# First attention joined to the gated network without a block boundary, and the last network's loop written out among the retention's last elements

## The chip, the cores and the metric

The kernel runs on one core of a Trainium2 chip. The metric is the device time of one execution in microseconds (us). The core has five engines that run their own instruction streams and meet through semaphores: TensorE (PE: matmuls; PEld: its weight loads), VectorE (DVE), ScalarE (ACT), GpSimd (POOL), and SyncE (SP), which here only issues DMA transfers. TensorE writes its results into eight PSUM banks of 128 x 512 fp32 each; the other tensors lie in SBUF.

## The reference, cut to what is computed

For 16 batch elements of 128 x 128 values, four steps run one after the other, each added to `x`. (1) A small attention against a side input, whose result goes into a causal 16-head attention with rotary embedding. (2) A gated network, once with the weights of one of 5 experts chosen per element (`itok_B_0_2`) and once with shared weights, mixed by a softmax of two logits from row 0 of both; its result goes into a mixture of 8 linear experts of which the top two count. (3) A pooling with a mask chosen per element, then a retention (4 heads) with gate. (4) A linear layer with weights chosen per element, then a network with fp8-rounded hidden values and an fp16 output.

```
x = x + L0_attn(L0_cond(x, side, side, embed, itok_5), Wq, Wk, Wv, Wo)
x = x + L0_ffn(L0_cond2(x, itok_2, Wi0, Wi1, Wo, sWi0, sWi1, sWo, g0, g1), Wg, bg, We, be)
x = x + L1_attn(L1_cond(x, W1, b1, v, itok_2), Wq, Wk, Wv, Wg, Wo, gn_weight)
x = x + L1_ffn(L1_cond2(x, itok_7, weight, bias), w1, b1, w2, b2)
# gated network: gelu(x @ wi0) * (x @ wi1) @ wo, for the expert's and for the shared weights
```

## The kernel before

One batch element is one tile of 128 x 128; `xx[:, 0]` holds all 16 as rows, `xx[:, 1]` the same transposed. Every stage is a software pipeline over the 16 elements, written out by hand in the order of issue on each engine; the engines wait for each other through counting semaphores (`ge(engine, semaphore, count)`). Names in the rows: `ps` is PSUM, an arrow points from the inputs to the output, and in the instruction stream of TensorE one fp32 matmul is profiled as two passes (x32 in the trace is x16 in the code).

**First block** (`layer0_attention`). In turn t of TensorE's loop, element t gets its queries and keys (L268, L272), element t-1 its scores (L226), from which VectorE takes each row's maximum (L409); element t-3 its scores the other way round, less the maxima (`bounds` L237, `turned` L231), which ScalarE turns into exponentials (`exps`, L342, four per element) and GpSimd masks (`below`, L183, four per element); element t-4 is weighed: `values` (L243, pth with vz) and `sums` (L243, pth with heads), both into bank 7, then VectorE takes the reciprocal (L422) and the product `aot` (L425); element t-5 gets its result (L307, L308), which VectorE adds to `xx` (L454). The exponentials of one element go through banks 5 and 6 only: groups 2 and 3 first, then groups 0 and 1. Turns 16 to 20 drain this pipeline, with nothing else among it. SyncE issues the inputs, then all weights of the later stages (L1307), then the 16 masks in a loop (L1364).

**The boundary.** `nc.Block()` ends with a barrier of all engines (L1371), and the next block starts with a branch.

**Second block** (`layer0_ffn`, `layer1_attention`, `layer1_quantized_ffn`, whose instruction streams follow each other without a barrier). The gated network: `up` (L577, 8 matmuls each for shared weights `swi` and the expert's `ewi`), gelu on ScalarE (L706), product `hid` on VectorE (L777), `down` (L584, 4 matmuls). The order on TensorE per turn is up shared(t), down expert(t-1), up expert(t), down shared(t-1). SyncE loads an expert's weights (L541 to L543, three transfers of 256 KB) into one of two buffers; the load for element t waits until `down` of the expert's part of element t-2 is over. Then the mixture (L628, L643, L894) and the retention (L1011 to L1063; on the other engines L989 and L996 POOL, L1141 DVE `cg`, L1098 ACT). The retention's element t is finished in turn t+4; turns 18 and 19 drain it.

**The last network** works on 8 pairs of elements: GpSimd copies the pair's weights (`wsel`, L1213), TensorE multiplies (L1227), VectorE adds a bias (`ysb`, L1276), TensorE widens (L1234, 4 matmuls of 256 columns), ScalarE rounds to fp8 (`hq`, L1261), TensorE narrows (L1243, 8 matmuls), VectorE adds twice (L1282, L1286), SyncE writes out. `steps()` (L62) writes the first four turns out, runs two iterations of a hardware loop of two turns each, and writes the last two out. TensorE's stream has all of the retention before the first L1227. Banks: 0 and 1 for L1227, 2 to 5 for L1234, 6 and 7 for L1243.

## Time and profile before

| | |
|---|---|
| median of 3 runs | 448.7 us (448.05 to 453.22) |
| the profiled execution, its own time | 448.46 us |
| its span in the trace | 446.8 us |
| TensorE busy (PE) | 401.6 us, 90% |
| VectorE, ScalarE, GpSimd busy | 243.2, 179.7, 146.9 us |
| mean granted TensorE clock | 0.961 of full speed |

The profiled execution's time is 1.7 us above its span: what lies around the first and the last instruction. The page shows the whole; the stretches that the change touches are read from the timeline (instructions in order of time), from the waits of TensorE in a stretch, and from the windows (busy time of each engine and the granted clock in a stretch). "Busy" for a matmul ends at a modelled time, so that a matmul which is followed at once by another seems to overlap it slightly.

### The profile page before, as it was taken

The page shows a single profiled execution, that of the slowest core. Times are in us where ns is not written, and L with a number is a line of the kernel's source. Part 1 is how long each engine was busy: PE and PEld are TensorE (multiplying, and loading weights), DVE is VectorE, ACT ScalarE, POOL GpSimd, SP SyncE. Part 2 cuts the span into 40 slices and gives each one's busy share as a digit, 9 for nine tenths or more (in the row PEclk, how much of TensorE's full clock was granted, in tenths as well). Part 3 has the DMA queues.
Part 4 walks back from the last instruction along what each step waited for, and adds up shares of the span by engine and source line. Part 5 has one row for each costly group of instructions (what it writes and reads, how often), then busy time and mean ns, then how long its engine had stood idle before and what let it go on. Part 6 is the DMA issues. An engine that isn't in the chain of part 4 may idle for free.

```text
span 446.8 us, 10983 instructions
## 1 busy us (share of the span) xinstructions
PE 401.6 (90%) x3715; PEld 306.5 (69%) x3715; DVE 243.2 (54%) x1045; ACT 179.7 (40%) x550; POOL 146.9 (33%) x348
## 2 busy tenths in 40 slices
PE   5987999999998866999999999999799999997895
PEld 2544565565654446999999988777567787776684
DVE  2275868868777422222224637775247776765243
ACT  1336666666654412222234423110235545552164
POOL 1356787776766320000002051020023334333120
PEclk9799999999998998999999999999889999997599
DMA  8420000000451004445443220000000000000012
GB/s 284 156 75 12 8 13 10 9 14 7 120 184 48 20 3 142 142 116 163 147 142 118 97 72 1 0 2 1 0 1 0 3 1 1 4 0 1 0 36 60
DMA packets 18887, 24.74 MB, mean 55 GB/s; under 512 B 3058, under 2 KB 10386, under 8 KB 18706
## 3 DMA queue, kind: packets, MB, share of 16 engines
q1 hardware_dynamic: 17682, 22.88, 16.3%
q10 hardware_dynamic: 1152, 1.18, 0.8%
q8 instruction: 30, 0.49, 0.5%
q14 instruction: 23, 0.19, 0.1%
HBM read 23.01 MB, written 1.05 MB: 54 GB/s over the span
## 4 chain that ended last, share of the span: by engine, by line
PE 33%; issue 11%; POOL 6%; DMA 5%; DVE 3%; SPq 2%; ACT 1%; ACTq 0%; POOLq 0%; DVEq 0%
PE ps L577 9%; PE ps L643 6%; DMA ewo<-in_ewo 5%; PE ps L584 4%; PE ps L1234 3%; POOL rs L996 3%; POOL qk L989 2%; PE ps L628 2%; PE ps L1227 1%; PE ps L1011 1%; PE ps L1026 1%; SPq L542 1%; PE ps L1243 1%; PE ps L607 1%; PE ps L637 1%
## 5 line engine op out<-in xcount | busy, mean ns | idle before, releaser
L409 DVE CUSTOM_DVE_ANT_0 nsh<-causal,ps 128x128 f32<-128x128 f32 x256 | 55.8, 284 | 9.5 <-PE ps L226 8.1
L777 DVE TENSOR_TENSOR hid<-gel,ps 128x512 f32<-128x512 f32 x32 | 22.0, 687 | 63.6 <-ACT gel L706 63.6
L342 ACT ACTIVATE pth<-ps 128x512 f32<-128x512 f32 x64 | 34.8, 595 | 27.9 <-PE ps L231 27.9
L183 POOL TENSOR_SCALAR_AFFINE_SELECT pth<-pth 128x512 f32<-128x512 f32 x64 | 39.3, 639 | 19.0 <-ACT pth L342 18.9
L706 ACT ACTIVATE gel<-ps 128x512 f32<-128x512 f32 x32 | 19.1, 597 | 65.2 <-PE ps L577 65.2
L226 PE MATMUL ps<-kbd,qkr 32*128 32x512 f32 x128 | 37.0, 652 | 5.9 <-DVE nmh L409 5.9
L577 PE MATMUL ps<-xx,ewi 128*128 128x128 f32 x256 | 33.6, 287 | 5.9 <-DMA ewo<-in_ewo 5.9
L989 POOL TENSOR_TENSOR qk<-rtm 128x256 f32<-128x256 f32 x16 | 11.6, 727 | 76.3 <-DVE rtm L1155 76.3
L577 PEld LDWEIGHTS ps<-xx,ewi 128*128 128x128 f32 x256 | 31.4, 200 | 7.2 <-DMA ewo<-in_ewo 7.0
L231 PE MATMUL ps<-qbd,qkr 32*128 32x512 f32 x128 | 35.3, 628 | 0.0
L643 PE MATMUL ps<-we,sc 128*128 128x128 f32 x256 | 32.8, 281 | 0.0
L577 PE MATMUL ps<-xx,swi 128*128 128x128 f32 x256 | 31.6, 276 | 0.8 <-PEq L1371 0.8
L169 POOL TENSOR_SCALAR kbd<-qkr,own 128x128 f32<-128x128 f32 x64 | 22.8, 375 | 27.5 <-DVE qkr L445 27.5
L643 PEld LDWEIGHTS ps<-we,sc 128*128 128x128 f32 x256 | 29.8, 191 | 2.3 <-issue 1.1
L577 PEld LDWEIGHTS ps<-xx,swi 128*128 128x128 f32 x256 | 29.9, 192 | 1.0 <-issue 1.0
L554 POOL TENSOR_SCALAR est<-est,wgt 128x128 f32<-128x128 f32 x12 | 4.2, 375 | 75.8 <-DVE wgt L802 75.8
L268 PEld LDWEIGHTS ps<-yts,wqk 128*128 128x128 f32 x128 | 15.9, 195 | 11.4 <-issue 11.4
L894 DVE TENSOR_TENSOR sc<-c2t,ps 128x512 f32<-128x512 f32 x32 | 20.5, 683 | 4.9 <-PE ps L628 4.7
L175 POOL TENSOR_SCALAR qbd<-qkr,own 128x128 f32<-128x128 f32 x64 | 22.8, 376 | 0.0
L409 DVE DVE_READ_ACCUMULATOR2_ANT nmh<- 128x1 f32 x256 | 21.3, 83 | 0.0
L1026 PEld LDWEIGHTS ps<-v,sd 128*128 128x128 f32 x128 | 16.3, 199 | 6.4 <-issue 4.7
L560 POOL TENSOR_SCALAR gbd<-gst,own 128x128 bf16<-128x128 bf16 x24 | 8.5, 375 | 36.7 <-ACT gst L727 36.7
(188 smaller groups left out, 885.0 us busy)
## 6 DMA issues: line engine op xcount, KB each, us to landing
ewi<-in_ewi SPq DMA_DIRECT2D x32, 256.0 KB, 2.9
ewo<-in_ewo SPq DMA_DIRECT2D x16, 256.0 KB, 3.6
mk<-in_masks SPq DMA_DIRECT2D x16, 64.5 KB, 1.9
vs<-in_v SPq DMA_DIRECT2D x16, 64.0 KB, 1.8
xx<-in_x SPq DMA_DIRECT2D x1, 1024.0 KB, 12.0
out_dram<-fin SPq DMA_DIRECT2D x8, 128.0 KB, 1.8
xx<-in_xt SPq DMA_DIRECT2D x1, 768.0 KB, 8.4
kt<-in_kt SPq DMA_DIRECT2D x1, 768.0 KB, 10.0
```

Source lines behind the costliest of these rows:

```text
L169: ins = pool.tensor_scalar(kbd[:, c % 2, j, :], qkr[:, c % 4, 1, :], own[:, 0, j:j + 1], 1.0, ALU.mult, ALU.mult)
L175: ins = pool.tensor_scalar(qbd[:, c % 4, j, :], qkr[:, c % 4, 0, :], own[:, 0, j:j + 1], 1.0, ALU.mult, ALU.mult)
L183: pool.affine_select(part, part, pattern=[[0, HQ], [1, P]], compare_op=ALU.is_ge, fill=0.0, base=0, channel_multiplier=-1).then_inc(a_se, 1)
L226: pe.matmul(bank[3 + g % 2], qkr[32 * g:32 * g + 32, h % 4, 0, :], kbd[32 * g:32 * g + 32, h % 2, :, :], start=True, stop=True).then_inc(a ...
L231: pe.matmul(bank[5 + g % 2], qkr[32 * g:32 * g + 32, m % 4, 1, :], qbd[32 * g:32 * g + 32, m % 4, :, :], start=False, stop=True).then_inc( ...
L342: act.activation(pth[:, m % 2, HQ * g:HQ * (g + 1), :], bank[5 + g % 2].rearrange("p (j q) -> p j q", j=HQ), ACT.Exp, scale=-1.0).then_inc ...
L409: ins = dve.tensor_tensor_reduce(nsh[:, g % 2, j, :], causal[:, :], bank[3 + g % 2][:, j * P:(j + 1) * P], 1.0, -3 * NEG, ALU.add, ALU.min ...
L577: ins = pe.matmul(bank[2 * w + j][:, c * P:(c + 1) * P], wi[:, j, c * P:(c + 1) * P], xx[:, 1, t, :], start=True, stop=True)
L643: ins = pe.matmul(to, sc[:, t % 2, e, :], load["we"][:, e * P:(e + 1) * P], start=False, stop=(e == NE - 1))
L777: dve.tensor_tensor(hid[:, t % 2, w, :], gel[:, w, :], bank[2 * w + 1], ALU.mult).then_inc(b_hid[w], 1)
L989: pool.tensor_tensor(qk1[:, j % 2, :, :], rtm[:, 0:4:2, :], rtm[:, 1:4:2, :], ALU.add).then_inc(e_rope, 1)
L1026: ins = pe.matmul(bank[3][:, c], sd[:, n % 2, h, :], v1[:, n % 2, c], start=True, stop=True)
```

## The change

Both layers now are one block each within a single `nc.Block()`: no barrier and no branch between the attention and the gated network. In detail:

- **TensorE at the first seam.** The loop stops in turn 16 after the scores. What is left of the attention is written out with the gated network's first matmuls among it: expert up(0), shared up(0), expert down(0), expert up(1), shared down(0). After it stand shared up(1) and shared up(2) in a row; from there on the order is that of before.
- **Banks.** For elements 14 and 15, groups 0 and 1 of the exponentials go through banks 3 and 4 (`turned_bank`), so all four groups have a bank of their own. The gated network and the mixture use the banks in another order (`room`): up uses 0, 2 (expert) and 3, 4 (shared).
- **ScalarE, VectorE, GpSimd** have the same instructions as before in one stream: ScalarE loads the gelu table after the last exponential; VectorE computes the four small tensors of the bias `bep` between the weighing of element 13 and its addition, and puts the first four products `hid` among the last weighings. ScalarE's second copy of the identity in bf16 is gone.
- **SyncE** loads the experts' weights for elements 0 and 1 directly after the attention's last `v` tile, ahead of the other weights and the masks; those for elements 2 to 15 follow after the masks, each under the same wait as before.
- **The last network** has no hardware loop and no lag between its parts on one engine; its pairs 0 to 3 are put among the retention's drain. It has four buffers instead of two for `hq` and `fin`, four output semaphores, and other banks (4 to 7 for L1234's results, 2 and 3 for L1243's). GpSimd copies the weights of pairs 0 and 1 before the retention starts, the others after the retention's last element. The semaphores `passed_*` are not increased any more.

The arithmetic is the same. The core of the diff (the functions of the gated network and the mixture are moved as they stand, with `room` for `bank`):

```diff
+    room = [bank[i] for i in (0, 2, 3, 4, 5, 6, 7, 1)]
+
+    def turned_bank(m, g):
+        return bank[3 + g % 2] if m >= B - 2 and g < 2 else bank[5 + g % 2]
...
+        sp.wait_ge(s_idx, 16)
+        expert(0)
+        expert(1)
         for group in ("mixture", "pooling", "retention", "quantized"):
             load.start(sp, group)
-        sp.wait_ge(s_idx, 16)
         mask_loads(sp)
+        for t in range(2, B):
+            expert(t)
...
+        for t in range(-2, B + 1):
             c, h, e, m, o, u = t, t - 1, t - 2, t - 3, t - 4, t - 5
...
                 pe.transpose(bank[0][:, 0:P], pn[:, (c + 1) % 2, :], ident[:, :]).then_inc(a_ptp, 1)
+            if t == B:
+                break
             if is_in(o):
-                ge(pe, a_se, 4 * (o + 1))
...
+        def up(t, w, wi):
+            ge(pe, a_x, t + 1)
+            if w == 0:
+                pe.wait_ge(s_ew[t % 2], 48 * (t // 2 + 1))
...
+        load.wait(pe, "gated")
+        turn_maxima(B - 2)
+        values(B - 4)
+        result(B - 5)
+        sums(B - 4)
+        turn_maxima(B - 1)
+        bounds(B - 2, 2)
+        bounds(B - 2, 0)
+        turned(B - 2, 2)
+        turned(B - 2, 3)
+        turned(B - 2, 0)
+        turned(B - 2, 1)
+        result(B - 4)
+        values(B - 3)
+        sums(B - 3)
+        ge(pe, a_he, 4 * (B - 2) + 2)
+        bounds(B - 1, 2)
+        turned(B - 1, 2)
+        turned(B - 1, 3)
+        ge(pe, a_he, 4 * (B - 1))
+        bounds(B - 1, 0)
+        turned(B - 1, 0)
+        turned(B - 1, 1)
+        up(0, 0, ewi[:, 0])
+        result(B - 3)
+        values(B - 2)
+        sums(B - 2)
+        pe.wait_ge(a_he, 4 * B)
+        up(0, 1, load["swi"])
+        down(0, 0, ewo[:, 0])
+        result(B - 2)
+        values(B - 1)
+        sums(B - 1)
+        up(1, 0, ewi[:, 1])
+        down(0, 1, load["swo"])
+        result(B - 1)
...
+        spread_maxima(B - 1)
+        for m in (B - 2, B - 1):
+            for n in range(4):
+                exps(m, n)
+        act.preload_act_table(ACT.Gelu_apprx_tanh)
+        gelu(0, 0)
+        gelu(0, 1)
+        gelu(1, 0)
+        gelu(1, 1)
+        outputs(0)
...
+        weighed(B - 4)
+        added(B - 4)
+        weighed(B - 3)
+        load.wait(dve, "mixture")
...
+        added(B - 3)
+        hidden(0, 0)
+        weighed(B - 2)
+        hidden(0, 1)
+        added(B - 2)
+        weighed(B - 1)
+        hidden(1, 0)
+        added(B - 1)
+        hidden(1, 1)
+        for t in range(2, B):
...
+        selected(0)
+        selected(1)
...
+        select(0)
+        retained(LAST)
+        select(1)
+        turn_retained(LAST - 1)
+        widen(0)
+        project_back(LAST - 1)
+        select(2)
+        widen(1)
+        turn_result(LAST - 1)
+        turn_retained(LAST)
+        select(3)
+        widen(2)
+        project_back(LAST)
+        select(4)
+        widen(3)
+        turn_result(LAST)
+        narrow(0)
+        for g in range(1, PAIRS):
+            if g + 4 < PAIRS:
+                select(g + 4)
+            if g + 3 < PAIRS:
+                widen(g + 3)
+            narrow(g)
...
+        square(LAST)
+        turned_retained(LAST - 1)
+        load.wait(act, "quantized")
+        quantized(0)
+        turned_result(LAST - 1)
+        quantized(1)
+        turned_retained(LAST)
+        quantized(2)
+        turned_result(LAST)
+        for g in range(3, PAIRS):
+            quantized(g)
...
+        decayed(LAST)
+        gated(LAST - 1)
+        biased(0)
+        biased(1)
+        squares(LAST)
+        added(LAST - 1)
+        biased(2)
+        gated(LAST)
+        biased(3)
+        added(LAST)
...
-        block((layer0_attention, mask_loads))
-        block((layer0_ffn, None), (layer1_attention, None), (layer1_quantized_ffn, out))
...
+        with nc.Block() as on.block:
+            layer0(nc, D, on, mask_loads)
+            layer1(nc, D, on, out)
```

How TensorE's instructions stand at the first seam, before, from the sums of element 14 on (L243 is `values` with vz and `sums` with heads, L307 and L308 the result, L1371 and L569 the block's end and the branch into the next, L577 `up`):

```order
L243 MATMUL ps<-pth,heads 32x128 x16
L243 MATMUL ps<-pth,vz 32x128 x16
L307 MATMUL ps<-wo,aot 128x128
L308 MATMUL ps<-aot,wo 128x128
L243 MATMUL ps<-pth,heads 32x128 x16
L307 MATMUL ps<-wo,aot 128x128
L308 MATMUL ps<-aot,wo 128x128
L1371 UNCONDITIONAL_BRANCH
L569 UNCONDITIONAL_BRANCH
L577 MATMUL ps<-xx,swi 128x128 x8
L577 MATMUL ps<-xx,ewi 128x128 x8
L577 MATMUL ps<-xx,swi 128x128 x8
```

The same place of the changed kernel, from the sums of element 14 on (L355 is `values` and `sums`, L372 and L373 the result, L460 `up`, L467 `down`):

```order
L355 MATMUL ps<-pth,heads 32x128 x16
L460 MATMUL ps<-xx,swi 128x128 x8
L467 MATMUL ps<-hid,ewo 128x128 x4
L372 MATMUL ps<-wo,aot 128x128
L373 MATMUL ps<-aot,wo 128x128
L355 MATMUL ps<-pth,vz 32x128 x16
L355 MATMUL ps<-pth,heads 32x128 x16
L460 MATMUL ps<-xx,ewi 128x128 x8
L467 MATMUL ps<-hid,swo 128x128 x4
L372 MATMUL ps<-wo,aot 128x128
L373 MATMUL ps<-aot,wo 128x128
L460 MATMUL ps<-xx,swi 128x128 x16
```

The two branches are gone; the last result stands behind four pieces of the gated network (a fifth, expert up(0), stands above these rows), and the last row is shared up(1) with shared up(2) behind it.

TensorE at the second seam, before, from the retention's last turn but one on (L1026 `retained`, L1036, L1049 and L1063 turning, projecting and turning back, L1217 a branch, L1227 and L1234 the last network's first pair):

```order
L1063 MATMUL ps<-ident,xx 128x128
L1026 MATMUL ps<-v,sd 128x64 x4
L1036 MATMUL ps<-ident,cg 128x128 x2
L1049 MATMUL ps<-wo1g,cgt 128x128 x2
L1063 MATMUL ps<-ident,xx 128x128
L1036 MATMUL ps<-ident,cg 128x128 x2
L1049 MATMUL ps<-wo1g,cgt 128x128 x2
L1063 MATMUL ps<-ident,xx 128x128
L1217 UNCONDITIONAL_BRANCH
L1227 MATMUL ps<-xx,wsel 128x128 x4
L1234 MATMUL ps<-ysb,w1f 128x256 x4
```

The same place of the changed kernel (L1145 turning back, L1125 `retained`, L1132 turning, L1140 projecting, L1157 `select`, L1170 `widen`):

```order
L1145 MATMUL ps<-ident,xx 128x128
L1157 MATMUL ps<-xx,wsel 128x128 x2
L1125 MATMUL ps<-v,sd 128x64 x4
L1157 MATMUL ps<-xx,wsel 128x128 x2
L1132 MATMUL ps<-ident,cg 128x128 x2
L1170 MATMUL ps<-ysb,w1f 128x256 x4
L1140 MATMUL ps<-wo1g,cgt 128x128 x2
L1157 MATMUL ps<-xx,wsel 128x128 x2
L1170 MATMUL ps<-ysb,w1f 128x256 x4
L1145 MATMUL ps<-ident,xx 128x128
L1132 MATMUL ps<-ident,cg 128x128 x2
L1157 MATMUL ps<-xx,wsel 128x128 x2
```

The pieces of the retention's drain now have a `select` or a `widen` between them, so that pairs 0 to 3 are begun before element 15 is finished.

## Rows read from the trace of the kernel before

**Rows 1.** The page: the span

```profile
span 446.8 us, 10983 instructions
```

**Rows 2.** Windows: stretch, length, busy us (instructions) per engine, clock, DMA share, GB/s

```profile
144.60:182.10 37.50, 27.97 (x386) 21.94 (x383) 12.01 (x37) 11.69 (x24) 7.25 (x14) 0.94 0.18 53
182.10:262.00 79.90, 76.90 (x677) 75.75 (x676) 26.40 (x66) 25.93 (x49) 5.11 (x15) 1.00 0.43 138
407.44:418.20 10.76, 6.42 (x22) 4.52 (x23) 3.09 (x12) 1.98 (x6) 2.42 (x7) 0.56 0.00 0
407.44:444.43 36.99, 30.31 (x182) 25.29 (x182) 14.41 (x44) 14.54 (x38) 6.42 (x19) 0.82 0.09 25
408.90:422.30 13.40, 10.51 (x35) 8.00 (x36) 2.99 (x11) 1.71 (x5) 2.94 (x8) 0.50 0.00 0
142.50:145.90 3.40, 3.33 (x36) 1.73 (x40) 1.24 (x13) 1.08 (x2) 0.71 (x2) 0.50 0.15 39
```

**Rows 3.** TensorE's waits, 144.6 to 182.1: total us, times, longest

```profile
PE ps L577 <- DMA ewo<-in_ewo: 2.9, 1, 2.9
PE ps L237 <- ACT pth L342: 2.3, 2, 1.2
PE ps L243 <- DVE aot L425: 1.5, 1, 1.5
PE ps L307 <- DVE aot L425: 1.4, 1, 1.4
PE ps L577 <- PEq L1371: 0.8, 1, 0.8
```

**Rows 4.** Timeline: start, us, engine, line, instruction, [idle before <-releaser]; 149 to 190

```profile
149.58 1.09 ACT L342 ACTIVATE pth<-ps 128x512 f32<-128x512 f32 x2 [1.41 <-PE ps L231]
...
168.46 2.02 PE L577 MATMUL ps<-xx,swi 128*128 128x128 f32 x16 [0.80 <-PEq L1371]
...
173.36 3.60 PE L577 MATMUL ps<-xx,ewi 128*128 128x128 f32 x16 [2.88 <-DMA ewo<-in_ewo]
...
177.00 0.60 ACT L706 ACTIVATE gel<-ps 128x512 f32<-128x512 f32 x1 [5.88 <-PE ps L577]
177.63 0.69 DVE L777 TENSOR_TENSOR hid<-gel,ps 128x512 f32<-128x512 f32 x1 [5.79 <-ACT gel L706]
...
185.82 2.05 PE L577 MATMUL ps<-xx,ewi 128*128 128x128 f32 x16 [0.82 <-DMA ewo<-in_ewo]
```

**Rows 5.** TensorE's waits, 182.1 to 262

```profile
PE ps L577 <- DMA ewo<-in_ewo: 3.0, 5, 0.8
```

**Rows 6.** The page: DMA issues, KB each, median us from issue to landing

```profile
ewo<-in_ewo SPq DMA_DIRECT2D x16, 256.0 KB, 3.6
```

**Rows 7.** Timeline of SyncE's queue: the mask loads

```profile
125.90 22.82 SPq L1364 DMA_DIRECT2D mk<-in_masks  x16
```

**Rows 8.** TensorE's waits, 407.4 to 444.5

```profile
PE ps L1026 <- DVE cg L1141: 1.5, 1, 1.5
PE ps L1243 <- ACT hq L1261: 1.4, 1, 1.4
```

**Rows 9.** Timeline, 407 to the end

```profile
407.11 0.33 PE L1063 MATMUL ps<-ident,xx 128*128 128x128 f32 x1
...
412.09 1.01 POOL L996 TENSOR_TENSOR rs<-sv,half 128x4 f32<-128x4 f32 x1
...
413.05 0.30 POOL L1213 COPY wsel<-wsub 128x129 f32 x1
...
431.08 0.66 PE L1227 MATMUL ps<-xx,wsel 128*128 x4
...
433.75 0.66 PE L1227 MATMUL ps<-xx,wsel 128*128 x4
...
443.55 0.42 DVE L1282 TENSOR_TENSOR o<-ps,bq 128x256 f16<-128x256 f32 x1 [1.13 <-PE ps L1243]
444.01 0.42 DVE L1286 TENSOR_TENSOR fin<-o,xx 128x256 f32<-128x256 f16 x1
```

More of the change, by code:

```diff
@@ new lines, in spread_weights, with experts @@
+        def spread_weights(t):
+            r = slice(32 * (t % 4), 32 * (t % 4) + 32)
+            if t // 4 == 2:
+                pe.wait_ge(c_bd2, 1)
+            else:
+                ge(pe, c_bd, (1, 2, 2, 3)[t // 4])
+            ge(pe, c_sc, 2 * (t - 1))
+            for j in range(2):
+                ins = pe.matmul(spread(t)[j], ones[r, :], gbd[r, t // 4, 4 * j:4 * j + 4, :], start=True, stop=True)
+            ins.then_inc(c_gb, 1)
+        def experts(t):
+            r = slice(32 * (t % 4), 32 * (t % 4) + 32)
+            to = room[t % 2][:, 0:P]
+            ge(pe, c_xs, t - 1)
+            ge(pe, c_xt, t - 1)
+            for q in range(PARTS):
+                pe.matmul(to, gst[r, t // 4, :], bep[r, q, :], start=(q == 0), stop=False)
+            if t == 1:
+                gate_logits(1)
+            for e in range(NE):
+                if e % 4 == 0:
+                    pe.wait_ge(c_sc, 2 * t + e // 4 + 1)
+                ins = pe.matmul(to, sc[:, t % 2, e, :], load["we"][:, e * P:(e + 1) * P], start=False, stop=(e == NE - 1))
+            ins.then_inc(c_y, 1)
@@ new lines, in _ @@
+        sums(B - 1)
+        up(1, 0, ewi[:, 1])
+        down(0, 1, load["swo"])
+        result(B - 1)
+        for t in range(1, B + 1):
+            if t < B:
+                up(t, 1, load["swi"])
+            if t == B:
+                pe.wait_ge(b_hid[0], B)
+                pe.wait_ge(b_hid[1], B)
+                pe.wait_ge(b_bias, PARTS)
+                pe.wait_ge(c_L, 1)
+                pe.wait_ge(c_gt, 2)
+                spread_weights(0)
+            if t >= 2:
+                ge(pe, b_est, t - 2)
+                down(t - 1, 0, ewo[:, (t - 1) % 2])
+                if t < B:
+                    up(t, 0, ewi[:, t % 2])
+                down(t - 1, 1, load["swo"])
+            if t == SPLIT + 1:
+                gate_hidden(0)
+            if t == SPLIT + 2:
+                gate_logits(0)
+            if t == SPLIT + 4:
+                load.wait(pe, "mixture")
+                pe.wait_ge(a_x, B)
+                logits(0, 0)
+                logits(0, 1)
+            if t == SPLIT + 6:
+                turn_weights(0)
@@ new lines, in _ @@
+        for t in range(B):
+            if t + 1 < B and t + 1 != SPLIT:
+                spread_weights(t + 1)
+            experts(t)
+            if t + 1 == SPLIT:
+                spread_weights(t + 1)
+            if t >= 1:
+                turn(t - 1)
+            if t == 0:
+                gate_hidden(1)
+            if t == 3:
+                logits(1, 0)
+            if t == 4:
+                logits(1, 1)
+            if t == 6:
+                turn_weights(1)
+        turn(B - 1)
@@ L983, in _, with selected @@
         pool.wait_ge(e_half, 1)
+        load.wait(pool, "quantized")
+        def selected(g):
+            ge(pool, f_ys, g - 1)
+            for b in range(PAIR):
+                e = pool.value_load(idx[0:1, 2, PAIR * g + b:PAIR * g + b + 1], min_val=0, max_val=7)
+                ins = pool.tensor_copy(wsel[:, g % 2, b, :], load["wsub"][:, bass.ds(e, 1), :].rearrange("p o d -> p (o d)"))
+            ins.then_inc(f_w, 1)
+        selected(0)
+        selected(1)
         for t in range(2, B + 3):
@@ new lines, in widen, with narrow @@
+        def widen(g):
+            if g == 0:
+                load.wait(pe, "quantized")
+                pe.wait_ge(e_sd, B)
+                pe.wait_ge(d_z, B)
+            pe.wait_ge(f_ys, g + 1)
+            ge(pe, f_hq, g - 1)
+            for c in range(FC):
+                ins = pe.matmul(hidden_bank(g, c), load["w1f"][:, c, :], ysb[:, g % 2, :], start=True, stop=True)
+            ins.then_inc(f_h, 1)
+        def narrow(g):
+            if g == 0:
+                pe.wait_ge(on.f_q, 2)
+                pe.wait_ge(e_cg, B)
+            if g == 1:
+                pe.wait_ge(e_xt, B)
+            pe.wait_ge(f_hq, g + 1)
+            ge(pe, f_o16, g - 1)
+            for b in range(PAIR):
+                for c in range(FC):
+                    ins = pe.matmul(output_bank(g)[:, b * P:(b + 1) * P], hq[:, g % 4, c, b * P:(b + 1) * P], wq8[:, c, :],
+                                    start=(c == 0), stop=(c == FC - 1))
+            ins.then_inc(f_o, 1)
@@ L1004, in _ @@
+        for t in range(B + 2):
             k, j, n, i = t - 1, t - 2, t - 3, t - 4
```

860 lines of the change are left out of this document (388 added, 472 removed).

## The prediction, made before the changed kernel was run

> **What bounds the kernel now.** I read the page first, then the windows by stage, then TensorE's waits in the two stretches that the change rewrites, then the timeline there. The span is 446.8 us [rows 1] and TensorE is busy for 401.6 us of it, 90%, so what can be won is TensorE's idle time and the time in which its clock is granted at half. In the windows the long middle of the gated network shows TensorE busy for 76.90 of 79.90 us at full clock [rows 2]: no room. Two stretches are different. From 144.6 to 182.1 (the attention's drain, the block boundary, the gated network's first element) TensorE is busy for 27.97 of 37.50 us; from 407.44 to the last addition at 444.43 (the retention's drain and the last network) for 30.31 of 36.99 us, and in it stands a stretch of 13.40 us with a granted clock of 0.50 [rows 2]. I call them the first and the second seam. The sum is made against the profiled execution's own 448.46 us, 0.05% under the median of 448.7 us.
>
> **The first seam: what goes.** The difference of 37.50 and 27.97 is 9.5 us of idle, and the waits name 8.9 us of it [rows 3]: 2.9 us for the first expert's weights, whose loads SyncE issues only after the barrier; 2.3 us (twice 1.16) for exponentials, since element 14's and 15's second halves reuse banks 5 and 6; 1.5 and 1.4 us for VectorE's `aot` of elements 14 and 15, which a reciprocal and a product deliver after the sums; 0.8 us for the barrier and the branch. The rest are small waits for `nmbd`. The changed order puts work behind each: the exponentials of elements 14 and 15 have four banks, and ScalarE does two in 1.09 us [rows 4], so eight in 4.4 us while TensorE does some 8 us of weighings and results; `up` and `down` of elements 0 and 1 stand where `aot` was waited for. The early loads land long before: they stand ahead of the masks, which began at 125.90 [rows 7], and up(0) is due at about 156.
>
> Besides idle time, the clock: expert up(0) starts at 173.36 after the long waits and takes 3.60 us, where the same 16 passes take 2.05 us at 185.82 [rows 4]; with pipelining, and with what follows it, the low stretch costs 1.65 us. Without the waits it should not be there.
>
> **The first seam: what comes.** After the drain shared up(1) and shared up(2) stand in a row and share their banks, so up(2) waits for gelu (0.60 us) and product (0.69 us) of element 1 [rows 4]: with the handovers 1.5 us. Eight isolated pieces of work become contiguous; the busy time contains their modelled ends, some 0.1 us each, and I leave these 0.8 us out of the sum, for small handovers. ScalarE's table load and VectorE's four `bep` operations move under TensorE's weighings and cost nothing as long as gelu(0) is done by the end of up(0): it starts at about 157 us, needed at 162. Net: 9.5 + 1.65 - 1.5 = **9.7 us**. Bounds: 8.0 us if each of nine handovers leaves 0.2 us; 11.2 us if the 0.8 us do go and half of the wait for the product is covered.
>
> **The expert loads after it.** Each later load is issued under the same wait as before, and the middle has five waits for it, 3.0 us in all, the longest 0.8 us [rows 5]; a load's last part takes 3.6 us to land after its issue [rows 6], the queue's three issues and a register load come before it, and the TensorE work that covers them (two `up` and two `down`, 1.5 times the 3.60 us that an `up` takes at half clock [rows 4]: 5.4 us) is just used up. The one load that gains is that of element 2: its wait of 0.82 us at 185.82 [rows 4] goes, as `down(0)` frees its buffer some 10 us ahead of need. SyncE's masks, issued for 22.82 us from 125.90 on [rows 7], move 3 us later, to 152, still before this load is due at 161. So **0.8 us** more, between 0 and 1.5 (a second wait).
>
> **The second seam.** Of the 30.31 us busy, 10.51 us ran at 0.50 [rows 2]. TensorE's idle time goes together with it: the 1.5 us wait for `cg` at 408.9 [rows 8], after which the clock fell, and the drain's chain of turn, copy, project, add, turn back, in which TensorE idles for 10.76 - 6.42 = 4.3 us up to 418.20 [rows 2]. In the changed order selects and widenings fill these, TensorE is dense, and the clock should hold. Its work at full clock is 30.31 - 10.51/2 = 25.1 us. To it come: 1.0 us of the wait for `cg`, as one `select` of 0.5 us now covers a third of it; 0.9 us at `select(2)`, since GpSimd copies pair 2's weights only after `rs` of element 15, and in the trace it ends `rs` at 413.10 and shows the first copy from 413.05 [rows 9], 1.4 us a pair with its register loads, while TensorE comes to `select(2)` at about 413.0; and 2.3 us at the end: 0.3 us for the last `hq` and 2.0 us for VectorE, which has four pairs left at 0.46 + 0.44 us each [rows 9] when TensorE narrows them 0.45 us apart. The sum is 25.1 + 1.0 + 0.9 + 2.3 = 29.3 us, against 36.99: **7.7 us**. Bounds: 5.9 us with a low stretch of the shortest length seen, 3.40 us [rows 2], half of it lost; 9.5 us if GpSimd's copies and VectorE's additions are covered. The unrolling by itself is costed at nothing: inside the hardware loop a pair takes 433.75 - 431.08 = 2.67 us [rows 9], which is TensorE's own work (select, widen, narrow) with no gap. More buffers for `hq` and `fin` matter only in that nothing waits for them.
>
> The middle (mixture and retention) is unchanged in order; `up` gets one more semaphore in its wait list, always long reached.
>
> **Sum.** 9.7 + 0.8 + 7.7 = 18.2 us; 448.46 - 18.2 = **430.3 us**, 4.0% less.
>
> **The rivals.**
> *The clock falls again at a seam.* TensorE still has gaps of 1.5 us (up(2)) and 1.0 us (`cg`). For it: before 408.9 the rows have one wait of 1.5 us in otherwise dense work, and half clock behind it [rows 2, 8]. Against: 1.5 us for `aot` at the first seam was followed by work at full clock [rows 3], so a gap of this length does not always do it. Price: half of a low stretch of 3.4 us, 1.7 us at one seam, 3.4 us at both: 432.0 to 433.7 us. The Trainium skill (TensorE: Matmul & The Clock Gate, HAM oscillation) tells of a clock that falls in waits for DMA between bursts, and that making the work contiguous keeps it up. By that rule both new orders stay at 2.4 GHz and the sum stands; by the row at 408.9 a short gap can be enough, and the sum rises by this rival's price.
>
> *The fill does not fit: another engine holds the seam.* The in-order queues now couple two stages: VectorE's `ysb` of pair 2 stands ahead of `cg` of element 15, ScalarE's `hq` ahead of its copies for the drain. If a mis-ordered wait leaves half of the 4.3 us of idle in the drain, or 3.5 us of the waits for exponentials and the copy of `nmbd` at the first seam, the time is 2.1 or 3.5 us more, 432.4 to 433.8 us. For it: GpSimd's late copies are already such a case. Against: the busy times of VectorE, ScalarE and GpSimd in the second seam are 14.41, 14.54 and 6.42 us of 36.99 [rows 2].
>
> *The experts' loads take it back.* If each of the 13 loads from element 3 on is late by the longest wait seen, 0.8 us, that is 10.4 us in place of 3.0: 430.3 + 7.4 = 437.7 us; half of that, 434. For it: cover and load are nearly equal. Against: nothing is issued that would run beside them, and the waits before were only five.
>
> *Not faster: the last network runs at half clock to its end.* Place: the second seam from 408.9 on. Its 25.1 us of TensorE work would take 25.1 us more, 455.4 us in all, slower than before by 1.5%. It decides once the low stretch lasts 36 us (twice the 18.2 us). Against: the low stretch before ended after 13.4 us [rows 2] although TensorE had waits in it, and the last 22 us were dense at full clock.
>
> **How the numbers follow.** The forecast 0.66 (its own range 428 to 432.5 us, from the bounds of the three terms, which will not all lie on one side); the clock falls again 0.16; another engine holds a seam 0.08; the loads 0.05; not faster 0.02; something else 0.03. The forecast's lower bound is all three upper ends together, 448.46 - 11.2 - 1.5 - 9.5 = 426.3; upwards the clock and the coupling reach 433.8 us. The range 426 to 434.5 leaves out about half of the load case, the slow case and most of the unknown, 0.1 to 0.15. About 2% is what a measurement of this kernel can tell from no change: 439.7 us and below is faster. Everything but the slow case and some of the unknown lies there: faster 0.95, same 0.04, slower 0.01.
>
> **What would show it.** First seam: TensorE's idle time between the last scores and shared up(2) under 3 us, one wait of about 1.5 us for `hid` of element 1, none for a DMA before element 3, and full clock from about 146 us on; shared up(2) starting at about 172.4 us instead of 182.1. Middle: the same lengths, with four or five waits for `ewo`. Second seam: 29 us from the end of the last turn-back of the loop to the last addition, granted clock 1.00, a wait of 1.0 us for `cg`, one of 0.9 us for GpSimd's `wsel`, the last additions 0.9 us apart. Wrong would be: a granted clock of 0.50 at either seam, waits for ScalarE in the drain, or an element's period in the gated network above 6 us.

## The result, and the profile after

The changed kernel takes 423.31 us (median of 4 runs, 422.53 to 427.46) beside 449.32 us for the kernel before on the same chip (median of 4, 448.05 to 453.22): a ratio of 0.9426, 95% interval 0.934 to 0.9512. It is faster by 5.7%, or 26 us, where 18.2 us were forecast; 423.3 us lies under the range of 426 to 434.5. The profiled execution gives the same picture: its span goes from 446.8 us [rows 1] to 421.0 us.

Each profile can be cut at five points of TensorE's timeline: the scores of element 14, the end of element 15's scores, the start of the shared first product of element 2 (shared up(2)), the first product of the mixture, and the turn-back of `xx` after which the last seam begins. The lengths are differences of these starts, in us:

| stretch | before | after | difference | forecast |
|---|---|---|---|---|
| start to element 14's scores | 139.63 | 139.14 | -0.5 | 0 |
| scores of 14 and 15 | 4.96 | 4.01 | -0.95 | 0 |
| first seam, to shared up(2) | 37.57 | 24.22 | -13.35 | -9.7 |
| gated network, to the mixture | 83.28 | 80.58 | -2.7 | -0.8 |
| mixture and retention | 141.67 | 141.96 | +0.3 | 0 |
| second seam, to the span's end | 39.69 | 31.09 | -8.6 | -7.7 |

The two seams are where the time was to come from, and both gave more than forecast. These are the windows of after, as those of [rows 2]: stretch, its length, busy us and instructions of TensorE, its weight loads, VectorE, ScalarE and GpSimd, granted clock, DMA share, GB/s.

```profile
143.15:167.37 24.22, 22.66 (x386) 19.29 (x383) 12.77 (x37) 11.33 (x24) 7.09 (x14) 1.00 0.20 59
389.91:418.20 28.29, 24.98 (x187) 21.80 (x183) 13.94 (x45) 14.18 (x38) 5.11 (x15) 1.00 0.09 26
```

In the first seam the same 386 matmuls stand in both windows [rows 2]. TensorE's idle time fell from 9.53 to 1.56 us, as forecast (9.5 us less 1.5 us of a new wait). Its busy time fell from 27.97 to 22.66 us; the forecast had counted on 1.65 of these 5.3 us. In the second, 24.98 us of work (forecast: 25.1) are done in 28.29 us.

TensorE's waits in after, from 143.15 to 247 us and then from 389.9 us on (total us, times, longest):

```profile
PE ps L460 <- DVE hid L833: 1.5, 1, 1.5
PE ps L460 <- issue: 1.0, 2, 0.8
...
PE ps L1125 <- DVE cg L1354: 1.0, 1, 1.0
PE ps L1157 <- POOL wsel L1093: 0.6, 1, 0.6
PE ps L1132 <- ACT xx L1277: 0.5, 1, 0.5
PE ps L1184 <- DVE o L1378: 0.3, 2, 0.2
```

All of the first seam's old waits [rows 3] are gone; the first row is the new one at shared up(2), of just the 1.5 us that was worked out. In the gated network two waits without a named releaser ("issue"), 1.0 us together, stand where five of together 3.0 us stood [rows 5].

The two timelines of TensorE show where the busy time went: start, duration, line, operation, [idle before]. First before:

```profile
148.31 0.39 PE L237 MATMUL ps<-nmbd,minus 32*128 32x512 bf16 x2 [0.31 <-ACT nmbd L388]
148.53 1.03 PE L231 MATMUL ps<-qbd,qkr 32*128 32x512 f32 x4
150.72 0.39 PE L237 MATMUL ps<-nmbd,minus 32*128 32x512 bf16 x2 [1.16 <-ACT pth L342]
150.95 1.02 PE L231 MATMUL ps<-qbd,qkr 32*128 32x512 f32 x4
151.90 1.08 PE L243 MATMUL ps<-pth,vz 128*32 128x128 f32 x32
```

The same work of the same element (14) in after:

```profile
146.14 0.40 PE L349 MATMUL ps<-nmbd,minus 32*128 32x512 bf16 x4
146.37 1.03 PE L343 MATMUL ps<-qbd,qkr 32*128 32x512 f32 x8
147.45 0.49 PE L372 MATMUL ps<-wo,aot 128*128 128x128 f32 x2
147.77 0.39 PE L373 MATMUL ps<-aot,wo 128*128 128x128 f32 x2
148.09 1.08 PE L355 MATMUL ps<-pth,vz 128*32 128x128 f32 x32
```

The rows count passes, two for each fp32 matmul. Eight passes (four matmuls, one on each band of 32 rows) take 1.03 us, as long as four passes (two matmuls on two bands) did. An element's turned scores hold TensorE for 147.45 - 146.14 = 1.31 us instead of twice 1.18 (150.72 to 151.90), and the wait between the halves is gone as well.

### The profile page after: what moved, and what is told of

Read it like the earlier page. It is cut to its first block, busy times and chain, and to the rows that moved or that the text cites. A ratio compares the mean times of both kernels' runs of the same rounds, so it can differ in the third digit from the quotient of the medians.

```text
span 421.0 us, 10900 instructions
## 1 busy us (share of the span) xinstructions
PE 389.2 (92%) x3715; PEld 300.6 (71%) x3715; DVE 242.6 (58%) x1045; ACT 178.6 (42%) x549; POOL 145.7 (35%) x347
## 3 DMA queue, kind: packets, MB, share of 16 engines
q10 hardware_dynamic: 1152, 1.18, 0.9%
## 4 chain that ended last, share of the span: by engine, by line
PE 58%; issue 16%; DVE 12%; POOL 7%; ACT 5%; DMA 1%; POOLq 1%; SPq 0%; DVEq 0%; ACTq 0%
PE ps L460 14%; PE ps L467 7%; PE ps L526 6%; PE ps L338 6%; DVE nsh L776 5%; PE ps L355 4%; POOL rs L1110 3%; PE ps L1170 3%; DVE rdn L782 2%; POOL qk L1103 2%; PE ps L433 2%; ACT pth L635 2%; PE ps L511 2%; PE ps L331 1%; DMA kt<-in_kt 1%
## 5 line engine op out<-in xcount | busy, mean ns | idle before, releaser
L338 PE MATMUL ps<-kbd,qkr 32*128 32x512 f32 x128 | 36.1, 636 | 6.0 <-DVE nmh L776 6.0
L460 PE MATMUL ps<-xx,swi 128*128 128x128 f32 x256 | 31.7, 277 | 1.5 <-DVE hid L833 1.5
L460 PE MATMUL ps<-xx,ewi 128*128 128x128 f32 x256 | 31.7, 277 | 1.1 <-issue 1.0
L259 POOL TENSOR_SCALAR kbd<-qkr,own 128x128 f32<-128x128 f32 x64 | 22.6, 372 | 28.4 <-DVE qkr L823 28.4
L343 PE MATMUL ps<-qbd,qkr 32*128 32x512 f32 x128 | 32.3, 611 | 0.0
L460 PEld LDWEIGHTS ps<-xx,ewi 128*128 128x128 f32 x256 | 29.8, 192 | 2.6 <-issue 2.6
L460 PEld LDWEIGHTS ps<-xx,swi 128*128 128x128 f32 x256 | 29.9, 192 | 1.9 <-issue 1.9
L642 ACT ACTIVATE nmbd<-ps,own 128x128 bf16<-128x128 bf16 x64 | 18.2, 369 | 4.5 <-PE ps L379 4.5
```

The costliest lines, as they stand in the source:

```text
L259: ins = pool.tensor_scalar(kbd[:, c % 2, j, :], qkr[:, c % 4, 1, :], own[:, 0, j:j + 1], 1.0, ALU.mult, ALU.mult)
L338: pe.matmul(bank[3 + g % 2], qkr[32 * g:32 * g + 32, h % 4, 0, :], kbd[32 * g:32 * g + 32, h % 2, :, :], start=True, stop=True).then_inc(a ...
L343: pe.matmul(turned_bank(m, g), qkr[32 * g:32 * g + 32, m % 4, 1, :], qbd[32 * g:32 * g + 32, m % 4, :, :], start=False, stop=True).then_in ...
L460: ins = pe.matmul(room[2 * w + j][:, c * P:(c + 1) * P], wi[:, j, c * P:(c + 1) * P], xx[:, 1, t, :], start=True, stop=True)
```

## The experiments

Where two kernels are compared, the ratio to the kernel before is what counts, since that kernel's own median drifts by a few tenths of a per cent between chips and hours (447.89 to 449.63 us). The changed kernel, measured once more, is the first.

**The changed kernel again.**

> The changed kernel itself, once more. Asked is whether its span holds a half-clock stretch at the first attention's last turns (142 to 146 us), which its first profile lacks and the kernel before and the kernel with the first seam alone have, at a price of 1.6 us. Theory (where the stretch falls is not set by the change, so 1.6 of the 25.8 us were no part of it): a median of 423 to 425, and a profile that may have the stretch again. Rival (the change keeps the clock full there): the median is 423.3 again, and no half clock between 140 and 150 us.

Measured: 424.21 us, ratio 0.9447 (0.9396 to 0.9499); span 421.1 us, granted clock 1.00 from 140 to 150 us. The stretches repeat the first profile's, except for the gated network: 138.87, 4.01, 24.22, 81.23, 141.69, 31.08. The full clock at 142 to 146 us is in both, which alone would speak for the rival; the other kernels are counted in the next section.

**Each seam alone.** The first seam's kernel has the changed kernel's first layer, the old retention and, as a stage of its own behind it, the old last network (the lines are against the changed kernel):

```diff
         with nc.Block() as on.block:
             layer0(nc, D, on, mask_loads)
-            layer1(nc, D, on, out)
+            layer1_attention(nc, D, on, None)
+            layer1_quantized_ffn(nc, D, on, out)
```

> The changed first layer alone (one block, the gated network among the attention's drain), the old retention and the old last network behind it. By the two traces the changed kernel gained 13.4 us between the drain's first and shared up(2), 1.4 us before it, 2.7 us in the gated network and 8.6 us in the last network (446.8 against 421.0 us of span). Theory: the parts are independent, so this kernel gains 17 us, to about 432 us. Rival: the forecast's own terms (9.7 + 0.8 us) were right and the rest came with the second seam or by chance: about 438.5 us.

Measured: 432.33 us, ratio 0.9678 (0.9622 to 0.9734), span 430.3 us.

The second seam's kernel is the one before with only the retention and the last network as the changed kernel has them:

```diff
-        block((layer0_ffn, None), (layer1_attention, None), (layer1_quantized_ffn, out))
+        block((layer0_ffn, None), (layer1, out))
```

> The changed second layer alone (last network written out among the retention's drain), behind the old first layer with its block boundary. Theory: 8.6 us less than before, about 440.5 us, and full clock in the drain. Rival: the clock falls there again in this execution (it fell before at 408.7): then 442 to 443 us. This execution also shows once more the old first seam, and the five waits for the experts' loads (3.0 us) if they belong to the old order.

Measured: 438.49 us, ratio 0.9814 (0.9759 to 0.9869), span 436.8 us.

The seams are independent: the second is 31.12 us long in the one that has it new and 38.85 us in the one that has it old, against 31.09 and 39.69 us. The spans fall by 16.5 and 10.0 us, together 26.5 us beside the 25.8 us of both. The old order of the second seam has a half-clock stretch in all four profiles that hold it (before, the first seam alone, and two kernels that follow: early loads in the old order, loop written out); the new order has one in one of its ten.

**The turned scores two by two.** The order of 14 and 15 is put so that the four turned score matmuls of an element (eight passes) stand two and two (four passes and four) instead of in a row:

```diff
         bounds(B - 2, 2)
-        bounds(B - 2, 0)
         turned(B - 2, 2)
         turned(B - 2, 3)
+        result(B - 4)
+        bounds(B - 2, 0)
         turned(B - 2, 0)
         turned(B - 2, 1)
-        result(B - 4)
...
         turned(B - 1, 3)
+        up(0, 0, ewi[:, 0])
         ge(pe, a_he, 4 * (B - 1))
```

> The changed kernel, but the four 32-row score matmuls of elements 14 and 15 two by two instead of four in a row: for 14 the result of element 12 between the pairs, for 15 the expert's up(0). Nothing is added or taken away. Theory: on four different groups of 32 rows four of them run side by side, which I had costed as two after two; then this kernel loses 0.95 us at either element and 0.2 us of the bounds each, 2.3 us in all, about 425.6 us. Rival: the four cost the same in pairs and the work saved in the seam lies elsewhere: no difference, 423.3 us.

Measured: 426.91 us, ratio 0.9518 (0.9478 to 0.9558); the changed kernel had 0.9426 and 0.9447, with intervals that touch this one, so it is the trace that decides. The first seam is 27.30 us long instead of 24.22. Of these 3.1 us, 0.5 us are half clock (1.57 us instead of 1.08 for the weighing of element 12), 2.3 us are the turned scores, as expected, and some 0.3 us lie at their neighbours. TensorE's timeline of this kernel:

```profile
147.13 0.39 PE L349 MATMUL ps<-nmbd,minus 32*128 32x512 bf16 x2
147.35 1.02 PE L343 MATMUL ps<-qbd,qkr 32*128 32x512 f32 x4
148.44 0.49 PE L372 MATMUL ps<-wo,aot 128*128 128x128 f32 x2
...
149.08 0.39 PE L349 MATMUL ps<-nmbd,minus 32*128 32x512 bf16 x2
149.31 1.02 PE L343 MATMUL ps<-qbd,qkr 32*128 32x512 f32 x4
150.26 1.08 PE L355 MATMUL ps<-pth,vz 128*32 128x128 f32 x32
```

Four passes take 1.02 us again, with no wait around them: what costs is that they are apart, not what they wait for. That settles the largest term that the forecast lacked. Whether it is the four bands or the four banks that let them run together isn't shown: in every run four bands go with four banks.

**The experts' loads, early alone and late.** First the kernel before, with the loads of the first two experts moved into its first block, ahead of the masks:

```diff
+        for t in range(2):
+            p = t
+            e = sp.value_load(idx[0:1, 1, t:t + 1], min_val=0, max_val=E0 - 1)
+            sp.dma_start(ewi[:, p, 0, :], ...)
...
-        for t in range(B):
+        for t in range(2, B):
             p = t % 2
             ge(sp, b_dn[0], t - 1)
```

> The kernel before with its block boundary, but the weights of experts 0 and 1 are loaded in the first block, ahead of the other weights. Theory: the wait of 2.9 us after the barrier goes, and the half clock that followed it (1.65 us), and the wait of 0.8 us for element 2's load stays or goes: 4.5 to 5.4 us less than before, about 444.4 us. Rival: the clock falls in the drain's other gaps instead, so that 2.9 us are all: about 446.4 us.

Measured: 441.69 us, ratio 0.9891 (0.9844 to 0.9938), by the ratio 4.9 us less than the kernel before, where 4.5 to 5.4 were expected; span 439.4 us. The 2.9 us wait is gone, and the clock stays full behind it, as expected. The seam is 33.84 us, 3.7 us shorter, although a half-clock stretch stands in it at 150 us (granted clock 0.57 from 148.9 to 152.9 us), which before stood at 142.5 to 145.9 us [rows 2]. The wait for element 2's load stays, at 1.1 us: in the old order its buffer comes free as late as before.

Then the changed kernel with these loads behind the masks:

```diff
-        expert(0)
-        expert(1)
         for group in ("mixture", "pooling", "retention", "quantized"):
             load.start(sp, group)
         mask_loads(sp)
-        for t in range(2, B):
+        sp.wait_ge(a_x, 13)
+        for t in range(B):
             expert(t)
```

> The changed kernel with the first two experts' weights loaded as late as its order allows: behind the masks and the other weights, and not before element 12's sum is done (about 149 us), where the changed kernel loads them about 20 us sooner. The first routed product comes at 151.2 us and a load takes 3.5 us to land. Theory: one wait of 1.5 to 2.5 us ahead of the first routed product, the time 2 us above the changed kernel, and half clock only if the gap starts it (then 1.5 us more). Rival (the early loads are worth nothing beyond their place in the code): no difference.

Measured: 428.99 us, ratio 0.9581 (0.9531 to 0.9631), 6.0 us above the changed kernel's 0.9447, and more than any theory had. TensorE's timeline:

```profile
155.29 3.58 PE L459 MATMUL ps<-xx,ewi 128*128 128x128 f32 x16 [3.21 <-DMA ewo<-in_ewo]
...
161.13 2.05 PE L459 MATMUL ps<-xx,swi 128*128 128x128 f32 x16
```

The wait is 3.2 us and the clock falls in it: 3.58 us for 16 passes instead of 2.05. Two terms of the forecast (the wait, and the clock that it costs) are seen here coming back together in the new order: 3.2 and 1.5 us of the 5.2 us by which the span is longer. Another 1.6 us is a half-clock stretch at 142 us, of which more below; the gated network is 0.8 us shorter.

**Three buffers for the experts' weights.**

```diff
-            p = t % 2
-            ge(sp, b_dn[0], t - 1)
+            p = t % 3
+            ge(sp, b_dn[0], t - 2)
```

> The changed kernel with three buffers for the routed experts' weights instead of two, so that each load starts one element (some 5 us) sooner. Theory (the waits left in the gated network, 0.9 to 2.4 us in the profiles so far, are for these loads, which land just in time): all of them go, and the time falls by 1.0 to 1.5 us against the changed kernel, 422.5 where that is 424. Rival (they are for something else, since the trace shows no releaser): the waits stay, and the time with them.

Measured: 421.11 us, ratio 0.9413 (0.9368 to 0.9457), span 420.2 us. The intervals overlap, so the gain is read from the trace, whose span also holds a half-clock stretch at 142 us. Every wait in the gated network is gone and the stretch is 78.64 us long, against 80.58 and 81.23 us with two buffers: 1.9 and 2.6 us less, where the listed waits are 1.0 and 0.9 us. The window of this kernel:

```profile
168.75:247.39 78.64, 78.12 (x699) 77.92 (x699) 26.87 (x66) 26.67 (x50) 8.33 (x24) 1.00 0.38 122
```

and of the changed kernel, measured again:

```profile
167.10:248.33 81.23, 79.69 (x699) 78.51 (x699) 26.90 (x66) 26.67 (x50) 8.37 (x24) 1.00 0.39 127
```

The same 699 passes have 1.6 us less of busy time. The starts of shared up tell why: behind the first interval (5.43 us in both) six follow with three buffers at exactly 5.36 us, with two, in this second window, at 5.36 to 5.67 us. The loads land just in time, and delays of 0.1 to 0.3 us are not listed as waits but stand in the busy time, whose ends are modelled. By the same measure the loads cost the kernel before some 83.28 - 78.64 = 4.6 us, where its waits name 3.0 [rows 5].

**The last network's loop written out alone.** The kernel before, with its `steps` for this network replaced by a plain loop:

```diff
+    def steps(eng, lag, step, count=PAIRS, after=None):
+        for t in range(count + lag):
+            step(t, t % 2, t // 2)
```

> The kernel before with the last network's loop alone written out, its place behind the retention kept. Theory (writing it out costs and brings nothing, the second seam's gain is the new order among the retention's last elements): 448 to 449, as before, with the period of a pair at 2.7 us. Rival (part of the second seam's 8.6 us is the loop's own overhead): 2 us or more below the kernel before.

Measured: 448.32 us, ratio 1.0018 (0.9986 to 1.005). The period of a pair in this kernel is that of the hardware loop [rows 9]:

```profile
430.93 0.66 PE L1233 MATMUL ps<-xx,wsel 128*128 128x128 f32 x4
...
433.61 0.66 PE L1233 MATMUL ps<-xx,wsel 128*128 128x128 f32 x4
```

2.68 us. Writing the loop out was only the means of mixing it with the retention. The Trainium skill (Runtime: NRT & Kernel Launch, Instruction fetch mechanics) warns that a taken branch can leave the fetched code and stall; this loop shows no such price, as its 2.67 us before had none to give back.

**What is left at the seams.** Three kernels, each on top of the one before it. The early second product:

```diff
+            if t == 1:
+                down(1, 0, ewo[:, 1])
             if t >= 2:
                 ge(pe, b_est, t - 2)
-                down(t - 1, 0, ewo[:, (t - 1) % 2])
+                if t > 2:
+                    down(t - 1, 0, ewo[:, (t - 1) % 2])
```

> The changed kernel with the expert half of element 1's second product put ahead of element 2's first product, into the 1.5 us wait for element 1's product of gelu and gate. The eight matmuls take 0.9 us in that wait's place. Theory (the wait is a chain of VectorE and ScalarE that runs on whatever TensorE does): the wait stays at its end and shrinks to some 0.6 us, 0.9 us less than the changed kernel. Rival (the product that is waited for is also what these matmuls need): no gain, the wait is the same 1.5 us, only at another instruction.

Measured: 423.37 us, ratio 0.9416 (0.9371 to 0.9461). The wait shrinks from 1.5 to 0.6 us, as expected; the 0.3% between the ratios would hold the 0.9 us, but the intervals overlap and the time alone doesn't show it.

With it, four buffers of copied weights:

```diff
-            ge(pool, f_ys, g - 1)
+            ge(pool, f_ys, g - 3)
...
-        selected(0)
-        selected(1)
+        for g in range(4):
+            selected(g)
```

> As the kernel with the early second product, and the last network's weights are copied for four pairs instead of two before the retention, into four buffers. Theory (the 0.6 us wait for GpSimd's copy at the second seam is for a buffer that came free late): that wait is gone, 0.6 us less than the kernel with the early second product alone. Rival: another wait (for the retention's xx on ScalarE, now 0.5 us) takes it up, and 0.1 or nothing is gained.

Measured: 422.87 us, ratio 0.9402 (0.9353 to 0.945). The wait for `wsel` is gone. The time is unclear again: in this profile the granted clock is 0.57 from 392 to 396 us, which takes back more than the wait gave:

```profile
391.22 1.08 PE L1128 MATMUL ps<-v,sd 128*128 128x64 f32 x8 [1.02 <-DVE cg L1357]
392.13 1.06 PE L1160 MATMUL ps<-xx,wsel 128*128 128x128 f32 x4
...
393.41 3.00 PE L1173 MATMUL ps<-ysb,w1f 128*128 128x256 f32 x8
```

The stretch begins 1.2 us behind the wait of 1.0 us for `cg`. The same wait stands in the changed kernel, where the last of these instructions takes 1.89 us. From the first of them to the next projection it is 5.03 us here and 3.36 us there, so that the half clock costs 1.7 us.

With both, the filled opening (two of its four places are shown):

```diff
+        def turn_over(times):
+            for _ in range(times):
+                pe.matmul(bank[6][:, 0:P], on.ones[:, :], on.ones[:, :], start=True, stop=True)
...
+                if k == 0:
+                    turn_over(8)
...
+            if t < 2:
+                turn_over(8)
```

> As the kernel with four buffers of copied weights, and 40 added 128-column matmuls of ones, whose result nobody reads, stand ahead of the first turns' waits in the retention's opening, where TensorE idles and its granted clock is 0.50 from 304 to 310 us. Theory (the idle opening is what lowers the clock): the granted clock stays 1.00 there, and the work that the half clock stretches is done up to 3.2 us sooner. Rival: the clock stays but the opening is paced by VectorE and ScalarE, and less than 1 us is gained; or the clock falls all the same, and the added matmuls cost up to 1 us.

Measured: 420.29 us, ratio 0.9357 (0.9311 to 0.9402), the changed kernel at 0.9447 (0.9396 to 0.9499) beside it, for all three together. First the opening in after, then in this kernel:

```profile
302.00:304.00 2.00, 0.73 (x4) 0.30 (x4) 0.63 (x4) 1.13 (x4) 0.00 (x0) 0.92 0.00 0
304.00:310.00 6.00, 6.00 (x20) 4.28 (x21) 1.50 (x5) 1.79 (x6) 0.72 (x1) 0.50 0.00 0
```

```profile
302.00:304.00 2.00, 1.73 (x16) 1.17 (x16) 0.94 (x4) 0.72 (x4) 0.00 (x0) 1.00 0.00 0
304.00:310.00 6.00, 5.41 (x58) 4.32 (x55) 1.76 (x10) 2.17 (x8) 0.00 (x0) 1.00 0.01 3
```

In after TensorE is idle for 1.3 of 2 us and then runs at half clock; with the added matmuls it is busy and the clock stays full. Mixture and retention take 139.94 us instead of 141.69: 1.75 us of the 3.2 us that the half clock seemed worth. That the other engines pace the rest is likely, but not shown. The Trainium skill (TensorE: Matmul & The Clock Gate, HAM oscillation) would have long gaps bring the clock down and contiguous work keep it up. The filled opening agrees; the half clock at 392 us, behind a single wait of 1.0 us that nine other profiles pass at full clock, is not of that kind.

**All together.** The three above and three buffers for the experts.

> The changed kernel with the early second product, four buffers of copied weights, the filled opening of the retention and three buffers for the experts. The first three together gave a ratio of 0.9357 to the kernel before, the changed kernel 0.9447 beside it. Theory: another 1.0 to 1.5 us for the loads, a ratio of about 0.933. Rival (the loads' waits stay): 0.936 again.

Measured: 418.46 us, ratio 0.9348 (0.9309 to 0.9387), span 415.9 us; its 6 runs lie between 417.99 and 419.39 us, where the changed kernel's lie between 422.15 and 426.65. It is the fastest version, 1.0% below the changed kernel, with intervals that don't overlap. By the ratio (0.9348 beside 0.9357) the third buffer adds little to the other three, though its gated network is 77.75 us long against their 80.46 us. In its profile the window from 304 to 310 us is busy and at full clock, and no half clock is left between 20 us and the last additions:

```profile
304.00:310.00 6.00, 5.96 (x43) 4.23 (x43) 3.50 (x10) 2.92 (x11) 1.05 (x2) 1.00 0.00 0
```

## Why the prediction was too small

Most waits and the clock were read rightly, and the sizes came out too small; the step that failed is the first seam's, which took TensorE's own work at its old length. Point by point, in the order of the prediction:

*First seam, idle time: right.* 9.5 us were to go and 1.5 us to come; 7.97 us net were measured, with the new wait at its place and of its size.

*First seam, the low clock of the first product: right.* It stays at full clock after and falls again with late loads.

*First seam, TensorE's own work: mis-sized, and this is the largest error.* The step took the 386 passes at their old durations. They fell by 3.7 us more than the 1.65 us of the clock. Of these, 2.1 us are the turned scores of elements 14 and 15 (twice 2 x 1.18 - 1.31), which two more banks let stand in a row; the forecast gave the four banks credit only for the waits. The trace of before had a hint of it. Scores alone, two matmuls on two bands, take 1.13 us at 20 us; where an earlier element's turned scores on the other two bands stand with them, both pairs together take hardly longer, 37.68 to 38.82 us:

```profile
20.11 1.13 PE L226 MATMUL ps<-kbd,qkr 32*128 32x512 f32 x4
...
37.68 0.70 PE L226 MATMUL ps<-kbd,qkr 32*128 32x512 f32 x2 [0.16 <-DVE nmh L409]
37.69 0.70 PE L231 MATMUL ps<-qbd,qkr 32*128 32x512 f32 x2
38.21 0.59 PE L226 MATMUL ps<-kbd,qkr 32*128 32x512 f32 x2
38.23 0.59 PE L231 MATMUL ps<-qbd,qkr 32*128 32x512 f32 x2
```

The drain of before had only two bands' matmuls in a row. Another 0.6 us is the weighing of element 12 at full clock (1.08 us instead of 1.70), and the remaining 0.9 us lie in 0.1 us here and there at pieces that now follow one another (behind the values of element 13 the next piece starts after 0.90 us instead of 1.01), about the 0.8 us of modelled ends that the prediction set aside as cover for small handovers. There were no such handovers. The experiment with the turned scores apart gives back 2.3 us at these scores.

*The low clock at 142 to 146 us: not in the sum at all.* It stood in the rows as a stretch of 3.40 us [rows 2], and with element 12's weighing it cost 0.95 + 0.6 us. After has none. It is no clear effect of the change, though so few profiles can't exclude that the change makes it rarer: of ten profiles of kernels with the joined first attention, whose TensorE instructions up to that point are the same, five have a half-clock stretch there (the first seam alone, the turned scores apart, three buffers, late loads, filled opening) and five have none. All four profiles with the old one have it, one of them at 150 us. What places it stays open. It is worth 1.6 of the 7.6 us that the forecast missed in the profiled pair, and half clock goes with the 4.5 us by which runs of one kernel differ: of the changed kernel's six runs in its second measurement, three take 425.5 to 426.7 us at a mean granted clock of 0.977 to 0.978 and three take 422.2 to 422.9 us at 0.982 to 0.988. In which stretch they lose it isn't shown.

*Expert loads: the mechanism right, the size off.* The wait of element 2 went and 0.8 us were forecast. The stretch fell by 2.7 us. Over the profiles with two buffers and this order from shared up(2) on it varies: 80.58, 81.23, 81.66, 82.20 us with the loads early in the joined order, 81.71, 82.59, 83.28 us where they are late in the old order. Means of 81.4 and 82.5 us give 1.1 us for the change, from ranges that overlap; the rest of the 2.7 us is within what profiles of one order differ by. (With late loads in the joined order it is 80.43 us: the loads' delay is all in the one wait ahead of it.) The step's other error was to price the middle at its named waits of 3.0 us as if nothing more could come of them.

*Second seam: right but for its end.* The wait for `cg` (1.0 us) is as forecast and so is the work (24.98 and 25.1 us); the clock holds. GpSimd's copy costs 0.6 us instead of 0.9. From the last matmul's end (417.34) to the last addition's (418.62) it is 1.3 us, and the last pairs of additions are 0.80 us apart, where 2.0 us and 0.9 us had been taken. A wait of 0.5 us for ScalarE's `xx` came in its place. By the forecast's own border, 0.33 us later than that of the table, the seam takes 28.4 us instead of 29.3.

*Unrolling at nothing: right*, and shown alone (ratio 1.0018).

*The rivals.* The clock did not fall at either seam in the changed kernel, but it did at 392 us in the kernel with four buffers of copied weights, behind the wait for `cg` that this rival named and at its price, 1.7 us: the rival was a real one. No engine held a seam, and the loads took nothing back.

The sum of the misses in the profiled pair: work side by side 2.1, modelled ends 0.9, low clock 1.55, loads 1.9, second seam 0.9, the start 0.5, less 0.3 in the retention: 7.6 us, the difference of 25.8 and 18.2. About 3.9 us of it (side by side, ends, second seam) are the change's own and could have been worked out; some 3.4 us (low clock, most of the loads) are within what profiles of one kernel vary by. The change's own 3.9 us alone would have given 430.3 - 3.9 = 426.4 us, just inside the range; it took the low clock and the loads as well to fall below it. A range whose lower end took the 3.9 us as bounds, 426 less 4, would have held the time.

## What to carry to other kernels

When a change puts work of the same kind next to itself, price it at what the group takes together, not at the sum of its old pieces: here four matmuls on four bands of 32 rows take no longer than two, but only where all four stand in a row, each with a bank of its own. When loads land just in time, compare the period of the loop with that of its work, not only the listed waits, and try one more buffer. Before the terms of a sum are trusted to 1 us, look where the trace shows half clock and put that into the range, since it moves from run to run.

## What the runs showed of the hardware

Two fp32 matmuls with 32 rows and 512 columns (four passes) take 1.03 us, and so do four of them (eight passes), when these use four bands of rows and four banks. The Trainium skill (TensorEngine Tiling (Array Packing), Key Properties) says that different tiles can run in parallel; the trace agrees, with a factor of two between two bands and four.

A wait of 3.2 us is followed by a granted clock of 0.50 (late loads), one of 1.5 us at shared up(2) is followed by half clock in none of six profiles, and the one of 1.0 us for `cg` in one of ten, at 392 us. In the old order, where a wait of 1.5 us for `cg` has others of 0.4 to 0.9 us behind it, half clock came in four of four. With the retention's opening filled and the loads' waits gone, the one profile has no half clock in the middle, and six runs lie within 0.3% of each other where those of the changed kernel spread over 1.1%. That the first follows from the second isn't shown: the stretch at 142 to 146 us comes and goes by itself.

A list of waits can understate a transfer: 0.9 us were listed and 2.6 us came back with a third buffer.
